# Expert choice, ranks and slots computed once for two blocks in a fused attention and mixture-of-experts kernel

### Which function is being tuned?

```python
def _layernorm(x, axis=-1, eps=1e-05):
    m = jnp.mean(x, axis=axis, keepdims=True)
    v = jnp.var(x, axis=axis, keepdims=True)
    return (x - m) / jnp.sqrt(v + eps)
...
    def _L0_attn_ref(x, qkv_w, qkv_b, proj_w, proj_b, projection_matrix):
        # H, M, HD = 16, 64, 8; favor_features: exp(data @ proj.T - |data|^2 / 2 - max) / sqrt(M) + 1e-6, data scaled by 1 / sqrt(HD)
        q_p = favor_features(q, projection_matrix)
        k_p = favor_features(k, projection_matrix)
        kv = jnp.einsum('bhnm,bhnv->bhmv', k_p, v)
        out = jnp.einsum('bhnm,bhmv->bhnv', q_p, kv)
        k_sum = jnp.sum(k_p, axis=2)
        normalizer = jnp.einsum('bhnm,bhm->bhn', q_p, k_sum)[..., None]
        out = out / (normalizer + EPS)
        ...
        return out @ proj_w.T + proj_b

    def _L0_ffn_ref(input, Wg, W1, b1, W2, b2):
        # E = 8 experts, D = 128, H = 256, TOP_K = 2
        logits = jnp.einsum('bsd,de->bse', input, Wg)
        probs = jax.nn.softmax(logits, axis=-1)
        top_vals, top_idx = jax.lax.top_k(probs, TOP_K)
        top_vals = top_vals / jnp.sum(top_vals, axis=-1, keepdims=True)
        ...
        h = jax.nn.relu(jnp.einsum('ebsd,edh->ebsh', xm, W1) + b1[:, None, None, :])
        y = jnp.einsum('ebsh,ehd->ebsd', h, W2) + b2[:, None, None, :]
        out = jnp.sum(y * jnp.moveaxis(scores, -1, 0)[..., None], axis=0)
        return out
    x = L0_attn_x          # (8, 1024, 128)
    xn = _layernorm(x, axis=-1)
    x = x + _L0_attn_ref(xn, ...) + _L0_ffn_ref(xn, ...)
```

### Which lines change?

The first two logits of a token and the slots of its two rows are no longer found block by block. Blocks 0 to 13 form seven groups of two; choice, ranks and slots of both blocks of a group are done in the group's second block, in instructions of twice the width. Blocks 14 and 15 are groups of one. The running count moves from the last row of `rank` to a tile of its own, `ends`, with an addition of its own. PE ranks once per group, with nine matmuls for a group of two, where a block took five. The buffers of routing are twice as wide, and the matmul input `chosen` is there once for each size of group. What POOL and ACT do is not edited. The diff, without the hunks that only rename the running count or clear the new tiles:

```diff
--- before.py
+++ after.py
@@ -144,13 +144,14 @@
         res = sb("res", [P, PER, BW])
 
         logits = sb("logits", [P, PER, BT, E])
-        logits_left = sb("logits_left", [P, BT, E])
-        marked, lane_key = sb("marked", [P, BT, E]), sb("lane_key", [P, BT])
-        row_if_chosen = sb("row_if_chosen", [P, K, BT, E])
-        is_choice = sb("is_choice", [P, K, BT, E])
-        chosen = sb("chosen", [P, BT + 1, E], F16)
-        rank = sb("rank", [P, PER, BT + 1, E])
-        slot32, slot = sb("slot32", [P, K * BT]), sb("slot", [P, NQ, K * BT], U32)
+        GT = PER * BT
+        logits_left = sb("logits_left", [P, GT, E])
+        marked, lane_key = sb("marked", [P, GT, E]), sb("lane_key", [P, GT])
+        row_if_chosen = sb("row_if_chosen", [P, K, GT, E])
+        is_choice = sb("is_choice", [P, K, GT, E])
+        chosen_two, chosen_one = sb("chosen_two", [P, GT + 1, E], F16), sb("chosen_one", [P, BT + 1, E], F16)
+        rank, ends = sb("rank", [P, 2, GT, E]), sb("ends", [P, 3, E])
+        slot32, slot = sb("slot32", [P, K, GT]), sb("slot", [P, NQ, K * BT], U32)
         cnt, steps_of, over = sb("cnt", [P, E]), sb("steps_of", [P, E]), sb("over", [P, E])
         tab = sb("tab", [P, START_AT + E], I32)
 
@@ -228,7 +229,7 @@
         tm, fm, totals, pj, qb = pair[0], pair[1], bank[4:6], bank[6], bank[7]
         mtq = qb[:, 0:BW // 2].bitcast(F16)
         bias_ps = totals[0][:, 0:2 * NB * NH].rearrange("p (b a o) -> p b a o", a=NH, o=2)
-        rank_ps = vb[:, 2 * (D + E):2 * (D + E) + (BT + 1) * E]
+        rank_ps = vb[:, 2 * (D + E):2 * (D + E) + (GT + 1) * E]
 
         xt_ps, z_ps, y_ps = bank[0:2], [bank[2:4], bank[6:8]], bank[4:6]
 
@@ -244,6 +245,15 @@
 
 
         Block = namedtuple("Block", "n k batch q turn")
+        Group = namedtuple("Group", "g first size")
+        GROUPS = [Group(g, PER * g, PER) for g in range(NB - 1)]
+        GROUPS += [Group(NB - 1 + n, NBLK - PER + n, 1) for n in range(PER)]
+
+        def group_of(b):
+            return next((u for u in GROUPS if u.first + u.size == b.n + 1), None)
+
+        def groups_before(n):
+            return sum(u.first + u.size <= n for u in GROUPS)
 
         def block_at(n):
...
@@ -737,61 +748,71 @@
                 nc.vector.tensor_tensor(out=d[:, :, HH:2 * HH], in0=halves(mx[:, t]), in1=d[:, :, 0:HH],
                                         op=ALU.subtract).then_inc(mx_ready, 1)
 
-            bc = lambda v: v.unsqueeze(2).to_broadcast([P, BT, E])
-            lanes_bc = lanes_sb[:].unsqueeze(1).to_broadcast([P, BT, E])
             CHOOSE = 12
 
-            def choose(b, n):
+            def choose(u, n):
 
                 r, part = divmod(n, 6)
                 if n == 0:
-                    dve.wait_ge(v_taken, 2 * b.n + 2)
+                    dve.wait_ge(v_taken, 2 * (u.first + u.size))
                 else:
-                    dve.wait_ge(choice_step, (CHOOSE - 1) * b.n + n)
-                if n == 4 and not (type(b.n) is int and b.n == 0):
-                    dve.wait_ge(slot_ready, b.n)
-                src = logits_left[:] if r else logits[:, b.k]
+                    dve.wait_ge(choice_step, (CHOOSE - 1) * u.g + n)
+                if n == 4 and u.g:
+                    dve.wait_ge(slot_ready, u.first)
+                nt, k = u.size * BT, u.first % PER
+                bc = lambda v: v.unsqueeze(2).to_broadcast([P, nt, E])
+                lanes_bc = lanes_sb[:].unsqueeze(1).to_broadcast([P, nt, E])
+                src = logits_left[:, 0:nt] if r else logits[:, k:k + u.size].rearrange("p k t e -> p (k t) e")
+                top = top_all[:, r, BT * u.first:BT * u.first + nt]
                 if part == 0:
-                    op = nc.vector.tensor_reduce(out=top_all[:, r, bass.ds(BT * b.n, BT)], in_=src, axis=AX.X, op=ALU.max)
+                    op = nc.vector.tensor_reduce(out=top, in_=src, axis=AX.X, op=ALU.max)
                 elif part == 1:
-                    op = nc.vector.tensor_tensor(out=marked[:], in0=src, in1=bc(top_all[:, r, bass.ds(BT * b.n, BT)]), op=ALU.is_equal)
+                    op = nc.vector.tensor_tensor(out=marked[:, 0:nt], in0=src, in1=bc(top), op=ALU.is_equal)
                 elif part == 2:
-                    op = nc.vector.tensor_tensor(out=marked[:], in0=marked[:], in1=lanes_bc, op=ALU.mult)
+                    op = nc.vector.tensor_tensor(out=marked[:, 0:nt], in0=marked[:, 0:nt], in1=lanes_bc, op=ALU.mult)
                 elif part == 3:
-                    op = nc.vector.tensor_reduce(out=lane_key[:], in_=marked[:], axis=AX.X, op=ALU.max)
+                    op = nc.vector.tensor_reduce(out=lane_key[:, 0:nt], in_=marked[:, 0:nt], axis=AX.X, op=ALU.max)
                 elif part == 4:
-                    op = nc.vector.tensor_tensor(out=is_choice[:, r], in0=lanes_bc, in1=bc(lane_key[:]), op=ALU.is_equal)
+                    op = nc.vector.tensor_tensor(out=is_choice[:, r, 0:nt], in0=lanes_bc, in1=bc(lane_key[:, 0:nt]), op=ALU.is_equal)
                 elif r == 0:
-                    op = nc.vector.scalar_tensor_tensor(out=logits_left[:], in0=is_choice[:, 0], scalar=-3e38, in1=src,
+                    op = nc.vector.scalar_tensor_tensor(out=logits_left[:, 0:nt], in0=is_choice[:, 0, 0:nt], scalar=-3e38, in1=src,
                                                         op0=ALU.mult, op1=ALU.add)
                 else:
-                    op = nc.vector.tensor_tensor(out=chosen[:, 0:BT], in0=is_choice[:, 0], in1=is_choice[:, 1], op=ALU.add)
+                    out = chosen_two if u.size == PER else chosen_one
+                    op = nc.vector.tensor_tensor(out=out[:, 0:nt], in0=is_choice[:, 0, 0:nt], in1=is_choice[:, 1, 0:nt], op=ALU.add)
                 op.then_inc(chosen_ready if n == CHOOSE - 1 else choice_step, 1)
 
-            def ranks(b):
-
-                dve.wait_ge(rank_done, b.n + 1)
-                nc.vector.tensor_tensor(out=rank[:, b.k], in0=rank_ps.rearrange("p (t e) -> p t e", e=E),
-                                        in1=rank[:, 1 - b.k, BT].unsqueeze(1).to_broadcast([P, BT + 1, E]),
-                                        op=ALU.add).then_inc(rank_ready, 1)
-
-            def slots(b, part):
-
+            def ranks(u):
+
+                dve.wait_ge(rank_done, u.g + 1)
+                nt = u.size * BT
+                ps = rank_ps.rearrange("p (t e) -> p t e", e=E)
+                so_far = ends[:, u.g % 2]
+                nc.vector.tensor_tensor(out=rank[:, u.g % 2, 0:nt], in0=ps[:, 0:nt], in1=so_far.unsqueeze(1).to_broadcast([P, nt, E]),
+                                        op=ALU.add)
+                nc.vector.tensor_tensor(out=ends[:, 1 - u.g % 2], in0=ps[:, nt], in1=so_far, op=ALU.add).then_inc(rank_ready, 1)
+
+            def slots(u, part):
+
+                nt = u.size * BT
                 if part == 0:
-                    dve.wait_ge(rank_ready, b.n + 1)
-                    nc.vector.tensor_tensor(out=row_if_chosen[:], in0=is_choice[:],
-                                            in1=rank[:, b.k, 0:BT].unsqueeze(1).to_broadcast([P, K, BT, E]),
+                    dve.wait_ge(rank_ready, u.g + 1)
+                    nc.vector.tensor_tensor(out=row_if_chosen[:, :, 0:nt], in0=is_choice[:, :, 0:nt],
+                                            in1=rank[:, u.g % 2, 0:nt].unsqueeze(1).to_broadcast([P, K, nt, E]),
                                             op=ALU.mult).then_inc(slot_part, 1)
                 elif part == 1:
-                    dve.wait_ge(slot_part, 2 * b.n + 1)
-                    nc.vector.tensor_reduce(out=slot32[:], in_=row_if_chosen[:].rearrange("p r t e -> p (r t) e"), axis=AX.X,
+                    dve.wait_ge(slot_part, 2 * u.g + 1)
+                    nc.vector.tensor_reduce(out=slot32[:, :, 0:nt], in_=row_if_chosen[:, :, 0:nt], axis=AX.X,
                                             op=ALU.add).then_inc(slot_part, 1)
                 else:
-                    dve.wait_ge(slot_part, 2 * b.n + 2)
-                    if not (type(b.n) is int and b.n < NQ):
-                        dve.wait_ge(slots_kept, b.n - NQ + 1)
-                        dve.wait_ge(scattered[b.q], 16 * K * BT * b.turn)
-                    nc.vector.tensor_copy(slot[:, b.q], slot32[:]).then_inc(slot_ready, 1)
+                    dve.wait_ge(slot_part, 2 * u.g + 2)
+                    for n in range(u.first, u.first + u.size):
+                        if n >= NQ:
+                            dve.wait_ge(slots_kept, n - NQ + 1)
+                            dve.wait_ge(scattered[n % NQ], 16 * K * BT * (n // NQ))
+                    q = u.first % NQ
+                    nc.vector.tensor_copy(slot[:, q:q + u.size].rearrange("p q (r t) -> p q r t", r=K),
+                                          slot32[:, :, 0:nt].rearrange("p r (q t) -> p q r t", t=BT)).then_inc(slot_ready, u.size)
 
             seen = [SETUP]
...
@@ -843,30 +864,31 @@
```

(76 more changed lines are left out.)

### What does the profiler show before the change?

The page is one execution under the profiler, slowest core; times in us unless marked ns, Lnnn a source line. Parts: engine busy times, 40 slices in busy tenths (PEclk is TensorE's granted clock), DMA queues, the critical chain, the costliest instruction groups (busy, mean ns, idle before and its releaser), DMA issues.

```text
span 622.7 us, 14205 instructions
## 1 busy us (share of the span) xinstructions
PE 517.0 (83%) x4784; PEld 299.5 (48%) x4784; DVE 466.6 (75%) x1346; ACT 317.5 (51%) x533; POOL 271.3 (44%) x309
## 2 busy tenths in 40 slices
PE   2888888888888764589999999878888888888894
PEld 1343433443344331269999999623344334333442
DVE  6788988989898785367777777556777777777764
ACT  1355555555565651134444444355566565656662
POOL 1066767667676673000000000174554555555453
PEclk9999999999999985579999999988999999999998
DMA  8411122111221114024555555312222223322232
GB/s 252 123 53 57 62 73 63 56 53 61 73 64 40 40 48 123 0 70 136 152 150 150 147 152 150 111 53 67 73 77 68 68 73 92 92 77 73 73 104 66
DMA packets 79620, 54.72 MB, mean 88 GB/s; under 512 B 8896, under 2 KB 74944, under 8 KB 79296
## 3 DMA queue, kind: packets, MB, share of 16 engines
q1 hardware_dynamic: 69264, 36.04, 20.5%
q0 software_dynamic: 8192, 16.79, 9.2%
q10 hardware_dynamic: 2096, 0.99, 0.6%
HBM read 29.94 MB, written 23.86 MB: 86 GB/s over the span
## 4 chain that ended last, share of the span: by engine, by line
PE 61%; DVE 17%; ACT 10%; issue 6%; POOL 3%; DMA 1%; ACTq 0%; POOLq 0%; DVEq 0%; SPq 0%
PE bank L1405 10%; PE pair L1165 6%; PE pair L1290 5%; PE pair L1155 5%; PE bank L1301 4%; PE bank L1264 4%; PE pair L1178 3%; ACT e_space L499 3%; PE bank L1189 3%; DVE mx L967 3%; PE bank L1136 3%; DVE mx L723 3%; POOL v_space L456 3%; DVE xn L698 2%; PE pair L1386 2%
## 5 line engine op out<-in xcount | busy, mean ns | idle before, releaser
L422 POOL DMA_INDIRECT x_rows<-xn,slot x128 | 127.5, 996 | 37.0 <-issue 37.0
L456 POOL DMA_INDIRECT v_space<-y_rows,slot x128 | 121.4, 948 | 42.9 <-issue 39.2
L967 DVE TENSOR_REDUCE mx<-pair 128x16 f32<-128x1024 f32 x64 | 78.3, 1223 | 35.2 <-PE pair L1155 35.2
L580 ACT ACTIVATE e_space<-pair 128x1024 f32<-128x1024 f32 x64 | 65.5, 1024 | 75.2 <-PE pair L1290 75.1
L723 DVE TENSOR_REDUCE mx<-pair 128x16 f32<-128x1024 f32 x64 | 78.1, 1220 | 24.6 <-PE pair L1165 24.6
L443 POOL COPY slot<-y_slots 128x8 uint32<-128x8 uint32 x16 | 3.0, 188 | 208.2 <-DMA y_rows<-y_tile 161.9
L499 ACT ACTIVATE e_space<-pair 128x1024 f32<-128x1024 f32 x64 | 65.6, 1026 | 31.8 <-PE pair L1178 31.8
L1405 PE MATMUL bank<-w_sb,hid 128*128 x568 | 75.5, 276 | 0.0
L1405 PEld LDWEIGHTS bank<-w_sb,hid 128*128 128x128 f32 x568 | 69.0, 192 | 1.5 <-issue 0.2
L1155 PE MATMUL pair<-feat_hi,stack 64*128 64x256 f16 x256 | 34.3, 288 | 31.6 <-DVE stack L962 25.3
L634 ACT ACTIVATE xt_hi<-pair 128x256 f16<-128x256 f32 x71 | 27.2, 384 | 61.4 <-PE pair L1386 61.4
(11 more groups left out here) (150 smaller groups left out, 1104.5 us busy)
## 6 DMA issues: line engine op xcount, KB each, us to landing
x_tile<-x_rows SPq DMA_DIRECT2D x71, 128.0 KB, 2.2
y_rows<-y_tile SPq DMA_DIRECT2D x71, 128.0 KB, 1.9
xb<-in_x SPq DMA_DIRECT2D x16, 256.0 KB, 3.0
x_back<-in_x SPq DMA_DIRECT2D x16, 256.0 KB, 3.8
out<-res SPq DMA_DIRECT2D x16, 256.0 KB, 2.7
w_sb<-in_w SPq DMA_DIRECT2D x2, 1024.0 KB, 6.5
x_rows<-xn,slot POOLq DMA_INDIRECT x128, 2.2
v_space<-y_rows,slot POOLq DMA_INDIRECT x128
```

Source lines behind the costliest of these rows:

```text
L422: pool.indirect_dma_start(x_rows[:, :], bass.IndirectOffsetOnAxis(ap=slot[:, b.q, r * BT + t:r * BT + t + 1], axis=0), xn[:, b.q, t], None ...
L456: pool.indirect_dma_start(y_got[:, b.k, n], None, y_rows[:, :], bass.IndirectOffsetOnAxis(ap=slot[:, b.q, n:n + 1], axis=0)).then_inc(gath ...
L580: nc.scalar.activation(e_query[:, b.k, i], fm[:, :], ACT.Exp).then_inc(qs_free, 1)
L967: nc.vector.tensor_reduce(out=mx[:, t], in_=tm[:, :].rearrange("p (h m) -> p h m", h=H), axis=AX.X, op=ALU.max, negate=True).then_inc(qmx_ ...
```

### How fast was the old version?

| | |
|---|---|
| time, median of 3 | 624.5 us (623.76 to 626.65) |
| time of the profiled execution | 624.47 us |
| its span | 622.7 us |
| PE, DVE, ACT, POOL busy | 83%, 75%, 51%, 44% |

### Faster or slower?

The edit cost 13.9% of the run time.

The changed kernel takes 710.79 us (median, 708.34 to 725.1) against 624.13 us for the kernel before: a ratio of 1.139 with a 95% interval of 1.132 to 1.145, about 86 us slower. One of its four runs, the one of 725.1 us, was in a slower state of the chip and is left out of the ratio. The profiled execution has a span of 707.9 us.

A forecast was written before the change was run, and what follows sets the result against it. POOL's unchanged order was taken to bind, a pair taking 33.4 us against 25.4: six periods add 48 us, the last late rstd 8.6, the first pair gives back 1.5, about +55 us; forecast 681 us, range 666 to 708.

The forecast's parts named there:

- The late rstd: On POOL behind an even block's eight dispatches: the odd block's rstd ends 11.7 us after the slots, DVE waits 8.6 us.
- The clock: On PE after each stall: matmuls at half the clock might add tens of us; only leans the range upward.
- The second rstd: On POOL behind the next eight dispatches: the following block's rstd ends 23.2 us after the slots, making a pair 33.4 us.
- old period: First stage before the change: a pair of blocks was taken to need 25.4 us.
- The saved instructions: On DVE: sixteen small operations fewer in each even block up to 12, saving 1 to 1.5 us per pair.
- the rest of the kernel keeps its time: After the first stage: the tail of tables, tiles and queries keeps its work; no time added.

### Why the prediction named the right cause and too small a loss

The main cause of the loss of 86 us is the place of one small instruction in POOL's program, the rstd (the factor by which DVE normalises a block's x into xn). The batched routing makes the slots of both blocks only at the end of a pair. POOL then enters the first block's eight dispatches (10 us of indirect DMAs) before the 1.04 us rstd of the block that DVE wants next, and DVE, whose instructions also run in order, waits 8.45 us for it, seven times, 59 us in all. PE idles behind DVE, its clock falls to half, and that makes the rest of the loss, about 25 us. With POOL's order changed so that the rstd comes first, and the batched routing kept, the kernel took 622.24 us, ratio 0.998 (0.994 to 1.003). With the old routing and only the rstd behind the dispatches it took 714.72 us, ratio 1.138.

**The late rstd.** Forecast: it ends 11.7 us after the slots, DVE wants it after 3.0, and waits 8.6 us, for odd blocks 3 to 15. Measured: it ended 11.4 us after them (82.41 to 93.80), and there were seven waits of up to 8.6 us, 59.2 in all. This step was right. The Trainium skill, "PSUM — Partial Sum Buffer", section "Engine vs sequencer instructions", says that the queues of ScalarE, VectorE and GpSimdE are strictly first in, first out; the trace agrees, with the rstd's input there at 82.56 and its start at 92.76, behind the eight dispatches that stand before it in the program.

**The clock. This is the step that failed.** The sum of +55 us held only the waits; half-speed matmuls after each wait were named as a risk that leans the range upward, and left at zero in the sum. They came after every wait. In one of them PE was idle for 8.7 us, the granted clock fell to 0.50 of full speed, that is to 1.2 GHz, and stayed there for the next 9 us, in which the keys' two matmuls took 2.07 us instead of 1.10. DVE then waited for features 2.09 and 3.71 us in that block. With 48 matmuls whose results nobody reads put into each gap, the clock stayed at 1.00, DVE's waits for features fell from 51.9 to 27.0 us, and the kernel took 684.9 us: the waits for the rstd alone cost about 61 us (ratio 1.098), the clock about 25 more (1.139 less 1.098; 22.4 us between the slots of block 1 and those of block 15 in the profiled executions). By the Trainium skill, "TensorE: Matmul & The Clock Gate", section "What's actually happening", the array's clock is at half rate when idle and is released by activity; the trace agrees, with 0.72 as the mean of the idle gap, inside which the clock fell, 0.50 behind it and 1.00 again after PE had worked for some us. With this term the sum would have been 80 us instead of 55, and on the 624.5 us of the kernel before about 704 us. The 55 alone gives 679.5 and not the 681 that was forecast; the measured 710.8 us lies beyond the upper end of 708.

**The second rstd.** Forecast: the rstd of the following block, behind POOL's next eight dispatches, also holds DVE up, and ends 23.2 us after the slots, so that a pair takes 33.4 us. (Its own terms add up to 23.1.) It did not hold DVE up. In the changed kernel POOL waited 1.97 to 3.57 us for DVE's variance before it. In the kernel with PE kept busy it started at 98.25, no sooner than DVE's variance was there, was done at 99.29, and DVE took it up only at 101.12, 24.6 us after the slots. A pair took 34.94 us there, which is the old 26.40 plus the one wait. The forecast's loss per pair, 8.0 us, came near the measured 8.54, and the sum of the waits (55 against 61) with it, but partly by luck: a period of 33.4 set by an rstd that held nothing up, less an old period taken 1.0 too short.

**The saved instructions.** Forecast: 1 to 1.5 us per pair gained. DVE's work did shrink by 1.1 us per pair, but the time did not. With the late rstd taken away a pair took 26.40 us with the batched routing and 26.40 us without. Over 158 us, six pairs, DVE worked 6.6 us less and waited 6.2 us more for the features from PE, 21.8 against 15.6 us. DVE had been busy 88% of that stretch, but what it would have reached sooner was not ready sooner. Which chain of engines sets the 26.40 us was not tested. The 25.4 us that the forecast took for the old period was twice the shorter of two block times (12.7 and 13.7 us); the true one is 26.4.

**What carried over.** That the rest of the kernel keeps its time was right: 83.0 of the 85.2 us between the two spans are there by the time of block 15's slots.

### What carries over to other kernels?

When work is batched on one engine, walk through the program of every other engine that takes its results: a short instruction with an early deadline may now stand behind a long burst that used to start at another moment, and an edit that touches no line of that engine cost 86 us of 624 here. Count an idle gap on PE at more than its length where the trace of before already shows the clock fall after weak stretches: here seven gaps of about 8.8 us cost 61 us by themselves and about 25 by the slow clock behind them. And a busy share of 88% is no proof that fewer instructions help: see what the engine would wait for next.

### What did the runs show of the hardware?

Added work made the kernel faster: with 336 matmuls more, whose results nobody reads, it took 684.9 us instead of 710.8, because the granted clock stayed at 1.00 through gaps that had ended at 0.50. The half clock outlasted each gap, and not by the same time: gaps of 8.8 to 9.1 us were followed by about 5 us at half speed three times (PE busy for 4.28 of 4.65 us behind the first), by about 9 us three times (7.83 of 8.85 us) and by 18 us once (16.19 of 17.95 us).

The first block does not run equally fast in every execution, even where the program is the same up to there: two 512-column matmuls took 0.39 us at 16.4 us in one profiled execution and 0.61 in the four others, in two of them until about 28 us. The changed kernel with and without the added matmuls, which start only in block 2, reached block 1's slots 4.1 us apart.

One indirect dispatch of 128 rows keeps POOL for about 1.0 us, and the next starts 1.26 to 1.35 us after the one before (82.84, 84.19), so that the eight that stand together in the program are a block of about 10 us (82.84 to 92.73) ahead of the rstd.
